# An attention and expert kernel on eight cores: another order of its items, all normalising on VectorE, and 26 of 64 idle matmuls left out

## The chip, the cores and the metric

The kernel runs on all 8 cores of one Trainium2 chip, without any exchange between them. Four cores share one of the two sequences, and each of them owns 256 of its 1,024 tokens. The metric is the device time of the slowest core, in microseconds (us). The median of three executions before the change is 108.03 us (107.88, 108.03, 109.35). A difference of under about 2% is called no change here.

## The reference

```python
x = L0_attn_summaries                      # 2 x 1024 x 128, float32
# layer 1: single head of width 128, causal, only the 8 largest scores of a row are kept
h = _layernorm(x); q, k, v = h @ Wq + bq, h @ Wk + bk, h @ Wv + bv
scores = einsum('bnd,bmd->bnm', q, k) / sqrt(128) + causal
attn = softmax(where top_k(scores, 8) keeps, else -inf)
x = x + (attn @ v) @ Wo + bo
# layer 2: y = _layernorm(x); x = x + ffn(y)
h = _rms(y, n1_w)                          # 16 heads of 8, q and k normalised per head, causal softmax
y = y + attention(h) @ wo.T                # its first 32 columns set to 0
xf = _rms(y, n2_w)                         # 4 experts, the 2 best of each token weighted
y + sum_e wts_e * expert_e(xf)             # its first 32 columns set to 0
```

## The kernel before, in words

A core works on all 8 tiles of 128 tokens of its sequence up to the keys and values of the second layer, and from there on its own 256 tokens alone. Nothing is scheduled on the chip: the string SCHEDULE is one list of items (kind, number, and behind @ the PSUM bank), and each engine runs through that list and takes the items that are its own, in that order. An item waits on semaphores for what it needs and for its bank. So the list sets the order on every engine, and between engines only the semaphores do. SIDE tells for kinds that more than one engine can do which engine does each number (v VectorE, p GpSimd, a ScalarE). IDLE tells how many matmuls on a tile of zeros each idle item issues, and what event it waits for; they compute nothing.

The items by stage, with their lines in the profile:

- Normalising: `ln` and `agg` (L822, L827) take mean and variance on VectorE, `root` (L585, L587) the power -0.5 on GpSimd, `xn` (L489) subtracts and scales a tile. Tiles come in blocks of 2, 2 and 4. `xT` (TensorE, L1073) transposes a block, `fold` (L1129 to L1134) multiplies the weights together, `q` (L1139) and `vo` (L1145) are projections, with ScalarE copying out of PSUM: `takeX` L708, `takefold` L700 to L704, `takeq` L714, `takevo` L717.
- Top-8 attention, for tile n over n + 1 key tiles: `scores` (L1155, L1157), `top` (L833, the 8 largest), `choose` (L839, marks them in repl), `negm` (L644, GpSimd), `exp` (L726, L727), `select` (zeroes all others: L847 on VectorE, L675 on GpSimd), `turn` (L1163, transposes), `takeT` (L734), `av` (L1170), `rden` and `x1` (L851, L858: the new row of x), `stats` and `z` (L862, L866), `bias` (L662, L666).
- Second layer, in groups of two tiles g = 0 to 3: `zroot` (L639, L641, GpSimd: scale, then a power), `zc` (L495, centre and scale two tiles), `zT`, `takez`, `kq` (L1185), `v` (L1192), `takekq` (L750, L751), `rms` (five small steps L875 to L887), `kn` (L504, L508), then the numbers are split into three bfloat16 parts (`hi` L760, `r1` L514, `mid` L763, `lo` L519 and L520, `more` L900 and L901, `moreh` L526), transposed (`keyT`, `qT`, L1201) and copied (`takeK` L531, `takeQ` L545). `pads` (L619 to L621) clears the space around these parts, `values` (L624) and `lower` (L626 to L631) are other memsets, all on GpSimd.
- Maxima of the second attention: `m` (L1223, L1225) and `mr` (L911), `most` (L652, L654), `qT2` (L1209). Then `s2` (L1239, L1244), `e2` (L785) and `v2` (L1254). `y` (L918 to L927) normalises the core's own rows.
- Experts: `hb` (L1287), `act` (L804 to L808), `down` (L1297), `out` (L1064), and small steps on VectorE for the weights.

Of the kernel before, what the change touches and what calls it, by code (L numbers as in the profile page):

```python
# [169 lines left out]
stats.1 takeT.2 turn.2@5 z.0 top.4 scores.5@0 choose.4 negm.4 zroot.0 exp.4 turn.3@4 top.5 scores.6@2 nqk.0 zc.0 negm.5 select.4 choose.5 takeT.3  # L170
zT.0@7 scores.7@5 takez.0 top.6 exp.5 choose.6 negm.6 select.5 av.2@4 exp.6 av.3@7 top.7 turn.4@0 takeT.4 rden.2 x1.2 kq.0@2 rden.3 negm.7 x1.3 bias.1
choose.7 vo.1@4 takekq.0 v.0@7 takevo.1 stats.2 turn.5@0 stats.3 exp.7 z.1 rms.0 zroot.1 av.4@2 select.6 rms.1 select.7 zc.1 idle.2@4 rden.4 turn.6@3
x1.4 takeT.5 zT.1@5 seed.0 av.5@2 takeV.0 takez.1 takeT.6 kq.1@0 rden.5 x1.5 turn.7@6 rms.2 stats.4 takekq.1 stats.5 rms.3 rms.4 z.2 av.6@3 takeT.7
rms.5 zroot.2 rms.6 kn.0 seed.1 zc.2 hi.0 av.7@1 rms.7 kn.1 rms.8 rms.9 rden.6 moreh.0 r1.0 x1.6 mid.0 stats.6 zT.2@0 rden.7 v.1@3 takez.2 x1.7 pads.2
stats.7 hi.1 kq.2@0 lo.0 takeV.1 more.0 takekq.2 r1.1 qT.0@3 z.3 keyT.0@5 moreh.1 zroot.3 mid.1 rms.10 keyT.1@0 takeK.0 v.2@6 rms.11 more.1 lo.1
takeQ.0 seed.2 takeK.1 kn.2 qT.1@7 rms.12 keyT.2@3 rms.13 zc.3 keyT.3@5 takeK.2 rms.14 takeQ.1 m.0@0 takeK.3 idle.3@4 mr.0 idle.4@7 most.0 zT.3@7 hi.2
m.1@2 takeV.2 r1.2 takez.3 m.2@5 mr.1 moreh.2 pads.3 kq.3@7 mid.2 qT2.0@0 mr.2 takekq.3 m.3@3 lo.2 takeQ2.0 rms.15 lower.0 m.4@6 more.2 most.1 rms.16
mr.3 qT.2@0 seed.3 most.2 keyT.4@1 keyT.5@2 takeK.4 rms.17 mr.4 v.3@4 kn.3 qT2.1@3 qT2.2@5 takeV.3 rms.18 takeQ2.1 takeQ2.2 m.5@6 takeK.5 rms.19
idle.5@4 takeQ.2 s2.0@3 e2.0 s2.1@1 mr.5 most.3 hi.3 m.6@3 e2.1 r1.3 s2.2@5 mr.6 mid.3 m.7@1 qT2.3@0 lo.3 mr.7 v2.0@7 takeQ2.3 m.8@3 e2.2 moreh.3
most.4 s2.3@1 more.3 m.9@5 mr.8 e2.3 keyT.6@0 qT.3@1 mr.9 takeK.6 keyT.7@4 takeQ.3 v2.1 takeK.7 v2.2 most.5 v2.3 s2.4@5 e2.4 y.0 m.10@0 sums.0 m.11@3  # L180
mr.10 e2.5 s2.5@6 v2.4@2 mr.11 m.12@0 qT2.4@5 m.13@6 mr.12 takeQ2.4 s2.6@3 e2.6 v2.5 mr.13 s2.7@0 e2.7 m.14@4 m.15@0 mr.14 v2.6 most.6 back.0@3 mr.15
qT2.5@7 v2.7 takeQ2.5 m.16@4 inverse.0 sums.1 m.17@0 e2.8 heads.0 mr.16 s2.8@6 s2.9@2 mr.17 m.18@4 e2.9 v2.8@7 mr.18 m.19@0 most.7 qT2.6@2 mr.19
s2.10@5 takeQ2.6 m.20@3 e2.10 back.1@2 mr.20 s2.11@0 v2.9 e2.11 s2.12@5 inverse.1 m.21@3 heads.1 y.1 e2.12 aoT.0@0 mr.21 s2.13@1 v2.10 e2.13 v2.11
e2.14 s2.14@3 s2.15@1 s2.16@5 root.3 v2.12 e2.15 v2.13 e2.16 y.2 v2.14 s2.17@1 takeA.0 s2.18@3 sums.2 e2.17 root.4 v2.15 qT2.7@5 proj.0@0 e2.18
s2.19@1 x2.0 s2.20@6 takeQ2.7 e2.19 v2.16@0 v2.17 base.0 e2.20 s2.21@1 x2.1 s2.22@3 v2.18 e2.21 v2.19 e2.22 s2.23@6 s2.24@1 x2.2 v2.20 sums.3 e2.23
# [1192 lines left out]
```

## Time and profile before

| | |
|---|---|
| median of three executions | 108.03 us (107.88 to 109.35) |
| the profiled execution, its own time | 107.71 us |
| its span on the slowest core (core 2) | 105.9 us |
| spans of the eight cores | 104.1 to 105.9 us |
| busy on core 2: PE, VectorE, ScalarE, GpSimd | 96.0, 82.4, 73.5, 41.4 us |

The page of the profile shows one execution on its slowest core. Busy times are shares of the span; the 40 slices cut the span into pieces of 2.65 us. The chain of waits is followed back from the last instruction. The timeline gives the instructions of a stretch: start, duration, engine, line, operation, output and inputs, and in brackets the idle time of the engine ahead of it, with what ended it. Instructions of the same form are merged into one row, so that the duration is that of the merged piece. PEld is TensorE's weight load.

### The profile page before, as it was taken

What the parts mean: (1) busy time and instruction counts of PE and PEld (TensorE: products, weight loads), DVE (VectorE), ACT (ScalarE), POOL (GpSimd) and SP (SyncE); (2) the same over time, 40 slices, a digit from 0 to 9 for tenths busy, and PEclk for the clock granted to TensorE, in tenths of its full rate; (3) what the DMA queues carried; (4) which work ended last, traced back from release to release, by engine and by line L of the source; (5) the groups of instructions that cost most, each with busy time, mean ns of one, the idle gap of its engine ahead of it and who ended that gap; (6) DMA issues with size and microseconds to landing.
All of it is one profiled execution on the core that took longest, in us unless ns stands there. A gap on an engine that the chain in (4) does not pass through costs nothing.

```text
span 105.9 us, 3037 instructions; the slowest of 8 cores (104.1 to 105.9 us)
## 1 busy us (share of the span) xinstructions
PE 96.0 (91%) x1134; PEld 73.6 (69%) x1134; DVE 82.4 (78%) x258; ACT 73.5 (69%) x160; POOL 41.4 (39%) x104
## 2 busy tenths in 40 slices
...
PEclk9999999999997599999999999999999999999999
...
DMA packets 2383, 4.18 MB, mean 39 GB/s; under 512 B 320, under 2 KB 1856, under 8 KB 2368
## 3 DMA queue, kind: packets, MB, share of 16 engines
...
## 4 chain that ended last, share of the span: by engine, by line
PE 44%; DVE 25%; POOL 10%; issue 9%; ACT 7%; DMA 3%; DVEq 0%; POOLq 0%
PE ps L1287 8%; PE ps L1254 8%; DVE mx L911 7%; PE ps L1223 6%; PE ps L1201 4%; PE ps L1239 4%; DVE repl L839 4%; DMA xs<-in_x 3%; PE ps L1170 3%; POOL sm L587 2%; ACT pt L785 2%; PE ps L1225 2%; PE ps L1073 2%; POOL tmp L489 2%; POOL zr L641 2%
## 5 line engine op out<-in xcount | busy, mean ns | idle before, releaser
L911 DVE TENSOR_REDUCE mx<-ps 128x1 f32<-128x768 f32 (+3 forms) x22 | 23.9, 1120 | 1.5 <-PE ps L1225 1.4
L785 ACT ACTIVATE pt<-ps 128x512 f32<-128x512 f32 (+3 forms) x30 | 19.2, 686 | 2.6 <-PE ps L1244 1.4
L1223 PE MATMUL ps<-kst,qst 128*128 128x512 bf16 (+1 forms) x48 | 13.3, 346 | 1.1 <-ACT pt L785 0.7
L1254 PE MATMUL ps<-pt,vg 128*32 128x128 f32 (+3 forms) x240 | 11.5, 301 | 0.0
L652 POOL CAST pad<-mx 128x8 bf16<-128x8 f32 x8 | 2.4, 301 | 20.6 <-DVE mx L911 20.6
L1170 PEld LDWEIGHTS ps<-vo,pselT 128*128 128x128 f32 x72 | 9.8, 215 | 1.0 <-issue 0.6
L1170 PE MATMUL ps<-vo,pselT 128*128 128x129 f32 x72 | 10.4, 302 | 0.0
L1155 PE MATMUL ps<-xT,qT 128*128 128x512 f32 (+3 forms) x24 | 9.1, 496 | 0.2 <-ACT qT L714 0.2
L531 ACT COPY kst<-ps 128x1024 bf16<-128x1024 bf16 x8 | 7.9, 1011 | 1.9 <-PE ps L1201 1.8
L1239 PEld LDWEIGHTS ps<-qst,kst 64*128 64x128 bf16 x240 | 5.4, 94 | 5.0 <-DVE mx L911 1.4
L1239 PE MATMUL ps<-qst,kst 64*128 64x64 bf16 (+3 forms) x240 | 8.2, 196 | 0.6 <-ACT kst L531 0.6
L1225 PE MATMUL ps<-cst,identb 128*128 128x256 bf16 x32 | 8.4, 272 | 0.0
L675 POOL TENSOR_TENSOR psel<-prob,repl 128x512 f32<-128x512 f32 (+3 forms) x4 | 7.0, 1744 | 2.7 <-ACT prob L727 2.7
L833 DVE MAX8 m<-ps 128x8 f32<-128x128 f32 (+7 forms) x8 | 6.0, 754 | 2.1 <-PE ps L1157 2.1
L1254 PEld LDWEIGHTS ps<-pt,vg 128*32 128x32 f32 x240 | 5.5, 108 | 2.4 <-ACT pt L785 0.6
L1117 PE MATMUL ps<-idle 128*128 128x128 bf16 x60 | 6.1, 278 | 1.1 <-DVE idle L813 1.0
L727 ACT ACTIVATE prob<-ps,negm 128x128 f32<-128x128 f32 (+7 forms) x8 | 5.9, 735 | 1.8 <-DVE repl L839 1.0
L1223 PEld LDWEIGHTS ps<-kst,qst 128*128 128x128 bf16 x48 | 3.6, 97 | 5.0 <-ACT pt L785 1.3
L1201 PE MATMUL ps<-identb,pad 128*128 128x128 bf16 x96 | 6.0, 219 | 1.0 <-POOL pad L520 0.6
L555 ACT COPY qst<-ps 64x256 bf16<-64x256 bf16 x12 | 4.4, 367 | 3.5 <-PE ps L1209 3.5
L1201 PEld LDWEIGHTS ps<-identb,pad 128*128 128x128 bf16 x96 | 5.5, 98 | 1.7 <-POOL pad L520 0.8
L1073 PE MATMUL ps<-ident,tmp 128*128 128x128 f32 x16 | 3.6, 297 | 3.4 <-DVE tmp L495 2.3
...
## 6 DMA issues: line engine op xcount, KB each, us to landing
...
```

What stands on the lines that cost most here:

```text
L531: copy(kst[:, :, t * P:(t + 1) * P], bank_of("keyT", t).bitcast(BF16).rearrange("p (n k) -> p n k", n=PAIRS)).then_inc(side_signal("takeK" ...
L675: pool.tensor_tensor(psel[:, n % 2, 0:wdt], prob[:, n % 2, 0:wdt], repl[:, n % 2, 0:wdt], ALU.subtract).then_inc(side_signal("select", n), 1)
L785: nc.scalar.activation(pt[:, n % NPT, :, :, 0:wdt], two("s2", n, 2 * CH).rearrange("p (a n q) -> p a n q", a=2, n=4)[:, :, :, 0:wdt], ACT. ...
L911: v.tensor_reduce(mx[:, g, p:p + np_], two("m", n, np_ * keys).rearrange("p (n k) -> p n k", n=np_), AX_X, ALU.max, negate=True).then_inc( ...
L1155: last = mm(bank[:, 0:wdt], qT[:, n * P:(n + 1) * P], xT[:, k0:k0 + wdt], start=True, stop=not diag)
L1170: last = mm(bank_of(what, n)[:, 0:D + 1], pselT[:, n % 2, kb * P:(kb + 1) * P], vo[:, kb, :], start=(kb == 0), stop=(kb == n))
L1201: last = nc.tensor.transpose(bb[:, p * P:(p + 1) * P], pad[:, g, AT[i] + 2 * SLOT * p:AT[i] + 2 * SLOT * (p + 1)], identb[:])
L1223: last = mm(both[:, at:at + wdt], ql, kst[:, p + i, k0:k0 + wdt], start=True, stop=not diag)
L1225: last = mm(both[:, at + wdt - 2 * P:at + wdt], identb[:], mask_q, start=False, stop=True)
L1239: last = mm(banks[:, a, i, 0:half], kst[rr, p, kb * P:(kb + 1) * P], ql, start=(i == 0), stop=not diag, skip_group_check=True)
L1254: last = mm(bank[32 * i:32 * i + 32, :, at:at + half], vg[:, kb, 4 * quad + i, :], pt[:, n % NPT, :, i, 0:half], start=first, stop=final)
L1287: last = mm(bank_of(what, n)[:, 0:P], wt, rr, start=(q == 0), stop=(q == nr - 1))
```

## The change

The new list holds the same items, each once, apart from four idle items that are gone: in IDLE only the first 30 matmuls and one lot of 8 are left, 38 in all instead of 64. `xn.6` and `xn.7` go from GpSimd to VectorE. The order differs throughout, and with it many bank numbers. No instruction's shape changes.

```diff
-IDLE = [(30, None, 0), (8, "ln_step", 2), (8, "agg_done", 2), (6, "xn_ready", 1), (4, "xT_done", 1), (4, "q_done", 1)]
+IDLE = [(30, None, 0), (8, "ln_step", 2)]
-SIDE = {"xn": "vvvvvvpp",
+SIDE = {"xn": "vvvvvvvv",
 SCHEDULE = """
-idle.0@7 pads.0 values.0 ln.0 root.0 ln.1 agg.0 ln.2 ln.3 agg.1 xn.0 idle.1@0 root.1 xn.1 fold.0@1 xn.2 xT.0@3 takefold.0 fold.1@7 takeX.0 xn.3 xT.1@4
+idle.0@1 root.0 ln.0 ln.1 agg.0 ln.2 ln.3 agg.1 xn.0 root.1 fold.0@2 xn.1 xT.0@7 xn.2 takefold.0 idle.1@5 takeX.0 takeq.0 q.0@2 xn.3 ln.4 fold.1@5
...
-            events = {"ln_step": ln_step, "agg_done": agg_done, "xn_ready": side_done["xn", "v"], "xT_done": xT_done, "q_done": q_done}
+            events = {"ln_step": ln_step}
```

On GpSimd, from `bias.1` (L666) on. Before:

```order
L666 TENSOR_TENSOR xq<-xq,bvo 128x512
L639 TENSOR_SCALAR zr<-mv 128x2
L641 TENSOR_TENSOR zr<-zr,half 128x2
L675 TENSOR_TENSOR psel<-prob,repl 128x1024
L639 TENSOR_SCALAR zr<-mv 128x2
L641 TENSOR_TENSOR zr<-zr,half 128x2
L495 TENSOR_SCALAR tmp<-xs,mv,zr 128x128 x2
L504 TENSOR_TENSOR kq<-kq,inv 128x384
L508 TENSOR_TENSOR kq<-kq,nqk 128x128
L619 MEMSET pad 128x16x7 x3
```

Now (the three memset rows stand three times in a row, for `pads.1`, `pads.2` and `pads.3`):

```order
L666 TENSOR_TENSOR xq<-xq,bvo 128x512
L639 TENSOR_SCALAR zr<-mv 128x2
L641 TENSOR_TENSOR zr<-zr,half 128x2
L675 TENSOR_TENSOR psel<-prob,repl 128x1024
L619 MEMSET pad 128x16x7 x3
L620 MEMSET pad 128x16
L621 MEMSET pad 128x2x16x2
```

`zroot.1` is still directly ahead of `select.7` (L675) on this queue; the fifteen memsets of three pads items now come right behind it. Further on, `zroot.3` and one pads item stood between `kn.1` (L504, L508) and `lo.1` (L519, L520); now `lo.1` comes right behind `kn.1`.

On VectorE, from the statistics of tiles 2 and 3 on. Before:

```order
L862 BN_STATS st<-xs 128x6 x2
L866 BN_AGGR mv<-st 128x2 x2
L875 TENSOR_REDUCE val<-sq 128x48
L847 SCALAR_TENSOR_TENSOR psel<-repl,prob 128x896
L879 TENSOR_SCALAR val<-val 128x48
L495 TENSOR_SCALAR tmp<-xs,mv,zr 128x128 x2
L851 RECIPROCAL rden<-ps 128x1
```

Now:

```order
L862 BN_STATS st<-xs 128x6 x2
L875 TENSOR_REDUCE val<-sq 128x48
L866 BN_AGGR mv<-st 128x2 x2
L879 TENSOR_SCALAR val<-val 128x48
L847 SCALAR_TENSOR_TENSOR psel<-repl,prob 128x896
L851 RECIPROCAL rden<-ps 128x1
L495 TENSOR_SCALAR tmp<-xs,mv,zr 128x128 x2
```

`z.1` (L866), for which `zroot.1` waits, has moved behind `rms.0` (L875), and `rden.4` (L851) ahead of `zc.1` (L495), which waits for `zroot.1`.

On TensorE, in the same place, from `v.0` (L1192) to `zT.1` (L1073). Before:

```order
L1192 MATMUL ps<-w,zTs 128x128 x2
L1163 MATMUL ps<-xq,psel 128x128 x6
L1170 MATMUL ps<-vo,pselT 128x129 x5
L1117 MATMUL ps<-idle 128x128 x8
L1163 MATMUL ps<-xq,psel 128x128 x7
L1073 MATMUL ps<-ident,tmp 128x128 x2
```

Now:

```order
L1192 MATMUL ps<-w,zTs 128x128 x2
L1170 MATMUL ps<-vo,pselT 128x129 x5
L1163 MATMUL ps<-xq,psel 128x128 x13
L1073 MATMUL ps<-ident,tmp 128x128 x2
L1170 MATMUL ps<-vo,pselT 128x129 x6
```

The eight idle matmuls are gone, and `turn.5` (six of the thirteen transposes of L1163) now runs behind `av.4` (L1170).

## Rows read from the trace of the kernel before

**Rows 1.** Page, busy time and slices: engine, busy us, share, instructions.
```profile
PE 96.0 (91%) x1134; PEld 73.6 (69%) x1134; DVE 82.4 (78%) x258; ACT 73.5 (69%) x160; POOL 41.4 (39%) x104
...
PEclk9999999999997599999999999999999999999999
```

**Rows 2.** Spans and mean granted clock of two cores.
```profile
core 1: 104.1 us, clock 1.000
core 2: 105.9 us, clock 0.984
```

**Rows 3.** Timeline of core 2, 27.4 to 36.2 us (start, us, what).
```profile
27.43 0.82 PE L1163 MATMUL ps<-xq,psel 128*128 128x128 f32 x6
...
27.95 0.52 DVE L875 TENSOR_REDUCE val<-sq 128x48 f32<-128x384 f32 x1
...
28.08 1.28 PE L1170 MATMUL ps<-vo,pselT 128*128 128x129 f32 x10
...
28.39 1.08 DVE L847 SCALAR_TENSOR_TENSOR psel<-repl,prob 128x896 f32<-128x896 f32 x1
28.40 1.65 POOL L641 TENSOR_TENSOR zr<-zr,half 128x2 f32<-128x2 f32 x1
28.71 1.11 ACT L727 ACTIVATE prob<-ps,negm 128x1024 f32<-128x1024 f32 x1
...
30.02 2.34 POOL L675 TENSOR_TENSOR psel<-prob,repl 128x1024 f32<-128x1024 f32 x1
30.08 2.62 DVE L495 TENSOR_SCALAR tmp<-xs,mv,zr 128x128 f32<-128x128 f32 x2 [0.51 <-POOL zr L641]
...
32.84 0.41 PE L1073 MATMUL ps<-ident,tmp 128*128 128x128 f32 x2 [2.26 <-DVE tmp L495]
33.21 2.95 PE L1170 MATMUL ps<-vo,pselT 128*128 128x129 f32 x12
```

**Rows 4.** Timeline of core 1, the same `av.5`.
```profile
32.96 1.61 PE L1170 MATMUL ps<-vo,pselT 128*128 128x129 f32 x12
```

**Rows 5.** Timeline of core 2, 10 to 27.4 us.
```profile
10.44 0.58 DVE L489 TENSOR_SCALAR tmp<-xs,mv,sm 128x128 f32<-128x128 f32 x2
...
10.53 0.97 PEld L1145 LDWEIGHTS ps<-wvo,xT 128*128 128x128 f32 x8 [0.22 <-issue]
...
10.91 2.01 POOL L489 TENSOR_SCALAR tmp<-xs,mv,sm 128x128 f32<-128x128 f32 x2
...
14.26 0.70 DVE L833 MAX8 m<-ps 128x8 f32<-128x512 f32 x1 [1.30 <-PE ps L1157]
...
17.87 0.80 DVE L833 MAX8 m<-ps 128x8 f32<-128x640 f32 x1
...
26.14 1.22 DVE L839 MATCH_REPLACE8 repl<-m,ps 128x1024 f32<-128x1024 f32 x1
```

**Rows 6.** Timeline of core 7, memsets beside a copy on VectorE.
```profile
40.76 0.44 POOL L619 MEMSET pad<- 128x112 f32 x3
...
40.88 0.40 DVE L900 COPY pad<-pad 128x256 bf16<-128x256 bf16 x1
```

**Rows 7.** Timeline of core 2, 42.8 to 45 us.
```profile
42.80 0.22 DVE L900 COPY pad<-pad 128x256 bf16<-128x256 bf16 x1
...
43.88 0.52 ACT L763 CAST pad<-kq 128x384 bf16<-128x384 f32 x1
...
44.18 0.78 POOL L641 TENSOR_TENSOR zr<-zr,half 128x2 f32<-128x2 f32 x1
```

**Rows 8.** Timeline of core 2, idle matmuls and the matmul behind them.
```profile
4.50 0.77 PEld L1117 LDWEIGHTS ps<-idle 128*128 128x128 bf16 x8 [0.40 <-DVE st L822]
...
48.12 0.65 PEld L1117 LDWEIGHTS ps<-idle 128*128 128x128 bf16 x10
...
49.15 0.10 PEld L1223 LDWEIGHTS ps<-kst,qst 128*128 128x128 bf16 x1 [0.21 <-ACT kst L531]
```

**Rows 9.** Timeline of core 2, the maxima of six `mr` items.
```profile
65.81 6.34 DVE L911 TENSOR_REDUCE mx<-ps 128x1 f32<-128x1024 f32 x6 [0.50 <-PE ps L1225]
```

More of the change, by code:

```diff
@@ L170 @@
[L170 to L185, printed above, removed]
@@ L194 @@
-down.4@2 glu.3 out.3 down.5@1 out.4 down.6@7 out.5 down.7@6 out.6 out.7
+idle.0@1 root.0 ln.0 ln.1 agg.0 ln.2 ln.3 agg.1 xn.0 root.1 fold.0@2 xn.1 xT.0@7 xn.2 takefold.0 idle.1@5 takeX.0 takeq.0 q.0@2 xn.3 ln.4 fold.1@5
+ln.5 ln.6 xT.1@6 ln.7 scores.0@3 agg.2 takeX.1 scores.1@4 takefold.1 root.2 top.0 q.1@2 choose.0 top.1 vo.0@6 takeq.1 choose.1 negm.0 negm.1 xn.4
+scores.2@5 xn.5 takevo.0 xn.6 xT.2@2 exp.0 xn.7 top.2 exp.1 scores.3@1 takeX.2 select.0 negm.2 select.1 choose.2 turn.0@7 turn.1@0 bias.0 takeT.0
@@ new lines @@
+q.2@3 top.3 exp.2 takeT.1 choose.3 av.0@2 takeq.2 av.1@0 rden.0 negm.3 x1.0 lower.0 scores.4@6 exp.3 rden.1 select.2 values.0 x1.1 turn.2@3 stats.0
+takeT.2 select.3 stats.1 scores.5@0 top.4 z.0 choose.4 negm.4 nqk.0 exp.4 scores.6@2 zroot.0 top.5 zc.0 negm.5 turn.3@4 select.4 choose.5 takeT.3
+zT.0@7 scores.7@5 takez.0 top.6 exp.5 choose.6 negm.6 pads.0 av.2@4 select.5 av.3@7 exp.6 top.7 turn.4@0 takeT.4 rden.2 rden.3 kq.0@2 x1.2 x1.3 negm.7
+bias.1 vo.1@3 choose.7 takekq.0 v.0@7 takevo.1 stats.2 stats.3 exp.7 rms.0 av.4@2 z.1 rms.1 select.6 zroot.1 turn.5@0 rden.4 zc.1 turn.6@3 takeT.5
@@ new lines @@
+select.7 x1.4 zT.1@6 seed.0 av.5@0 takez.1 rms.2 takeV.0 takeT.6 kq.1@5 pads.1 rden.5 x1.5 turn.7@1 takekq.1 stats.4 pads.2 stats.5 rms.3 z.2 pads.3
+av.6@4 rms.4 takeT.7 kn.0 zroot.2 rms.5 hi.0 zc.2 av.7@7 rms.6 r1.0 seed.1 mid.0 rms.7 rden.6 rms.8 moreh.0 rms.9 x1.6 kn.1 zT.2@1 rden.7 v.1@4
+takez.2 x1.7 lo.0 takeV.1 kq.2@3 hi.1 more.0 stats.6 keyT.0@5 takekq.2 r1.1 moreh.1 mid.1 stats.7 qT.0@3 rms.10 takeK.0 lo.1 v.2@2 z.3 rms.11 keyT.1@1
+more.1 seed.2 zroot.3 takeK.1 takeQ.0 keyT.2@4 keyT.3@7 rms.12 kn.2 takeK.2 rms.13 qT.1@3 rms.14 zc.3 m.0@5 takeK.3 takeQ.1 mr.0 hi.2 most.0 zT.3@7
@@ new lines @@
+m.1@3 takez.3 r1.2 m.2@0 mr.1 mid.2 m.3@6 takeV.2 most.1 moreh.2 mr.2 v.3@2 kq.3@4 takeV.3 takekq.3 mr.3 qT2.0@2 lo.2 qT2.1@1 takeQ2.0 m.4@3 rms.15
+takeQ2.1 more.2 most.2 rms.16 mr.4 keyT.4@6 seed.3 kn.3 qT.2@2 takeK.4 keyT.5@0 rms.17 qT2.2@1 rms.18 takeK.5 rms.19 s2.0@6 takeQ2.2 m.5@4 takeQ.2
+e2.0 s2.1@0 mr.5 m.6@2 most.3 hi.3 v2.0@7 e2.1 r1.3 s2.2@5 mr.6 mid.3 m.7@0 e2.2 v2.1 lo.3 mr.7 qT2.3@2 m.8@3 takeQ2.3 most.4 more.3 m.9@5 moreh.3
+s2.3@1 mr.8 keyT.6@0 e2.3 keyT.7@1 mr.9 takeK.6 qT.3@3 takeQ.3 takeK.7 v2.2 v2.3 s2.4@5 most.5 sums.0 e2.4 m.10@0 m.11@3 mr.10 qT2.4@7 s2.5@5 takeQ2.4
```

25 lines of the change are left out of this document (14 added, 11 removed).

## The prediction

> **What bounds the kernel now.** I read the busy shares first. No engine is full over the whole span: PE 91%, VectorE 78%, ScalarE 69% [rows 1], and the busy time of PE is modelled, so stages have to be told apart. Then I read the cores: core 2 took 105.9 us at a mean granted clock of 0.984, core 1 took 104.1 us at 1.000 [rows 2]. The slices place this lower clock in one spot, from about 32 to 37 us [rows 1]. The chain of waits says which engine each stretch belongs to: up to 30 us mostly VectorE (`top` and `choose` of one tile after the other), then a hole, from 33 to 47 us a chain that changes engines at each step, from 65 to 73 us VectorE again (six `mr` in a row without a gap, 6.34 us, [rows 9]), and from 74 us on nearly all TensorE.
>
> The timeline shows the hole. On VectorE `select.6` (L847) runs from 28.39 to 29.47. GpSimd's power of `zroot.1` (L641) starts beside it at 28.40 and takes 1.65 us, where the same operation takes 0.78 us at 44.18 [rows 3, 7]. It ends at 30.05. At 30.02 GpSimd goes on to `select.7` (L675, 2.34 us), at 30.08 VectorE starts `zc.1` (L495), whose two tiles take 2.62 us together, while two such operations take 0.58 us [rows 3, 5]. Each of the two engines has stood still for the length of the other's instruction. TensorE has nothing to do for 2.26 us until `zc.1` is done, and on core 2 the granted clock then falls to half, that is to 1.2 GHz: `av.5` takes 2.95 us there and 1.61 us on core 1 [rows 3, 4]. So this one place costs some 2.0 us for the stall (2.62 - 0.58) and another 1.3 us on each core whose clock falls. The slowest core is one of those.
>
> **Part 1, the front up to `choose.7`.** `xn.6` and `xn.7` took GpSimd 2.01 us, to 12.92, and the transposes of block 2 waited for them; on VectorE two such take 0.58 us [rows 5]. VectorE had the room: it stood idle for 1.30 us ahead of `top.3` [rows 5]. So the most to gain is 1.30 - 0.58 = 0.72 us. Against that, `vo.0` (0.97 us of weight loads, [rows 5]) now comes ahead of `scores.2` and `xT.2`, and its copy on ScalarE comes ahead of `exp.0`, which `select.0` needs. `z.0` returns behind `top.4`. I take 0.4 us, the middle of 0 and 0.72; a loss up to 0.3 isn't excluded, as `top.2` now starts behind both `vo.0` and four `xn`. From `top.4` (17.87) to the end of `choose.7` (27.36) VectorE is full and its work is the same [rows 5], so the 0.4 us is carried along. **-0.4 us**, bounds -0.7 and +0.3. The 1.7 us or so of memsets of `pads.0`, `values.0` and `lower.0`, now between GpSimd's other items, fall into its idle time (it is busy 41.4 of 105.9 us, [rows 1]); if that cover were gone they would delay `select.3` or `select.5` by up to 1 us.
>
> **Part 2, the hole.** `z.1` now stands behind `rms.0`, which takes 0.52 us [rows 3]. `zroot.1`'s power starts 0.5 us later against `choose.7`, falls again beside `select.6`, and ends some 0.58 us behind it (30.05 - 29.47, as now). `select.6` itself comes 0.5 us later, having `rms.0`, `z.1` and `rms.1` ahead of it. So `zroot.1` is ready at 30.05 - 0.4 + 0.5 = 30.15. Is `select.7` free to start then? Its `exp.7` ended at 29.82 (28.71 + 1.11, [rows 3]) and now ends about 0.4 earlier; `turn.5`, for which it also waits, ends about 29.6 by my walk: the two together took 1.28 + 0.82 us, from 27.43 to 29.36 in the other order [rows 3], and they now start some 0.1 us later, as `av.4` has to wait for its copied `vo` first. Both are ready before `zroot.1`. GpSimd goes on in its own queue, VectorE has to get a semaphore from it, and that cost it 0.06 us in the trace (30.02 against 30.08). So the planner's list may put `zc.1` ahead of `select.7`, but nothing on the chip does, and the stall of 2.0 us stays. **+0.1 us.** `idle.2` is gone, but `turn.5` behind `av.4` takes its place in time; the hole itself grows from 2.26 to about 2.7 us, and on one core or another the clock falls as before. I cost that at nothing, since the slowest core pays the 1.3 us already.
>
> Behind `select.7` GpSimd now has fifteen memsets instead of nothing. The nearest row is a copy of `more` (L900) on core 7 beside three such memsets: 0.40 us, against 0.22 us without them [rows 6, 7]. So a memset delays such a VectorE operation by about 0.18 us. `zc.1` has two tiles: **+0.2 us**, bounds 0 and 0.45 (both wait for a whole group of three, 0.44 us together).
>
> The Trainium skill, page "SBUF — State Buffer", section "SBUF: two separate sides", calls the port pair that VectorE and GpSimd share an exclusive lock, taken for a whole instruction by whichever starts first. By that rule a memset of GpSimd would hold up `zc.1` too; the sum would be as above if VectorE gets its turn after one memset, and that of the slower rival below if it doesn't.
>
> **Part 3, 33 to 47 us.** `kn.0` no longer waits behind `rms.5`, but group 1 ends this stretch: TensorE needs `lo.1` before the last key and query transposes. `lo.1` was held by `zroot.3`, whose power ends at 44.96 while `mid.1` (L763) was done at 44.40: about 0.5 us [rows 7], and it is out of the way now. **-0.5 us**, bounds 0 (`zc.2` and `kn.1`, later by the 0.3 us of part 2, hold it instead) and -0.6 (with `pads.2`, one more thing that stood ahead of it).
>
> **Part 4, the idle matmuls.** At 48.12 ten of them took 0.65 us, but the matmul behind them was released by `takeK` on ScalarE at 49.15 [rows 8]. ScalarE's copies hide them: **0**, bounds 0 and -0.3.
>
> **Part 5, from 50 us on.** `mr` needs VectorE and is full from 65.81 on, released there by TensorE after 0.50 us of idle time [rows 9]. One `v2` item, about 0.25 us of TensorE, is moved out from ahead of it: **-0.2 us**, bounds +0.5 and -0.7. `y.0` is moved out of the maxima too, but sat in front of that idle time, so it gives nothing. The rest is TensorE at work without pause, the same matmuls in another order: 0, with half a microsecond either way for waits that the order makes or ends.
>
> **The sum**: -0.4 + 0.1 + 0.2 - 0.5 - 0.2 = -0.8 at face value. Parts 1 and 3 are gains of single chains that have neighbours nearly as late (ScalarE's `takeK` copies end just ahead of the maxima), so I count half of it, -0.4. Against the profiled execution's 107.71 us (its span of 105.9 and 1.8 around it) that is 107.3. The median of the runs stands 0.3 us above that execution, so I predict **107.6 us**.
>
> **Rival A, the hole closes (faster).** If `select.7` is still waiting for `turn.5` or `exp.7` when the power ends, `zc.1` goes first. For it: `turn.5` is now behind `av.4`, and the list itself puts `zc.1` ahead of `select.7`. Against: both are ready 0.6 us too early by the walk above. It would take away 2.0 us, and with TensorE idle for a few tenths only the clock would not fall, 1.3 us more on the slowest core: 107.6 - 3.3 = 104.3.
>
> **Rival B, the memsets (slower).** VectorE's `zc.1` doesn't get its turn between GpSimd's memsets but behind them. The first three memsets of a pads item take 0.44 us [rows 6], so I put an item at 0.6 and the three at 1.8 us. TensorE would be idle for 4.5 us, and the clock would fall on all cores. It decides if `zc.1` starts its second tile over 1 us after `select.7` ends. 107.6 - 0.2 + 1.8 = 109.2, and up to 1.3 us more if the low clock lasts longer: 110.3 for the slowest core. Against it: the copy on core 7 waited for part of a group only [rows 6].
>
> **Rival C, a cold start (slower, small).** The eight idle matmuls at 4.50 us ran at 96 ns each, those at 48.12 at 65 ns [rows 8], so TensorE is not at full pace at the start. Now these eight run behind `xT.0`, after a pause of about 0.9 us. If full pace came one lot of items later, `q.0` to `scores.2` would take up to a microsecond more: 108.3.
>
> **How the numbers follow.** My forecast 0.65, with its own range 106.3 to 109.0 from the bounds above; A 0.14; B 0.12; C 0.09. The range for 8 in 10 is 105.7 to 109.5: it leaves out A, part of B, and little of the rest. Faster by over 2% (under 105.9) is A and the edge of the forecast, 0.19; slower by over 2% (over 110.2) the worse half of B and a little of the others, 0.10; within 2%, about what a measurement of this kernel can tell from no change, 0.71.
>
> **What would show it.** Part 1: `choose.7` ends at about 26.95. Part 2: L675 with 1,024 columns and L495 start within 0.1 us of each other near 30.1, and the two tiles of L495 take 2.7 to 3 us; the clock falls on some cores behind it. A would show as L495 at 0.6 us, and all cores near 104 us; B as L495 over 4 us. Part 3: L519 on GpSimd directly behind `mid.1`, and the first `m` (L1223) at least 0.2 us earlier than before. C: slow L1139 and L1155 before 10 us. The prediction is wrong if the maxima (L911) or the last TensorE stage is interrupted by new waits of more than half a microsecond, which I cannot see in the list.

## The result, and the profile after

The changed kernel takes 111.16 us (median of four executions, 110.6 to 111.29). The kernel before stands at 107.95 us (107.69 to 109.35) with a fourth execution counted. The ratio is 1.0296, with a 95% interval of 1.0246 to 1.0346: about 3.2 us slower. In some executions of either kernel one die runs over 1% longer at a lower clock, and the ratios leave these slower ones out. The forecast was 107.6 us, with a range up to 109.5, so it missed.

One number of the title and of the section on the change has to be put right. The lots in IDLE of the kernel before add up to 60 matmuls (30 + 8 + 8 + 6 + 4 + 4), and its trace shows 60 of them on each core, against 38 now. So 22 of 60 are gone, not 26 of 64.

The page of the changed kernel, busy time and two rows of the slices (40 slices of 2.73 us here), to be read against [rows 1]:

```profile
PE 96.1 (88%) x1105; PEld 74.8 (68%) x1112; DVE 85.2 (78%) x260; ACT 73.6 (67%) x160; POOL 39.3 (36%) x102
...
PE   6959999999823999978888998989999999999991
PEclk9999999999996559999999999999999999999999
```

Busy times are nearly those of before: VectorE has 2.8 us more, GpSimd 2.1 less. Still the span is 3.4 us longer. TensorE has a hole in the eleventh to thirteenth slice (8, 2, 3), and the low clock behind it takes three slices (6, 5, 5) instead of two. Mean clocks of two cores, to be read against [rows 2]:

```profile
core 2: 109.3 us, clock 0.966
core 5: 109.0 us, clock 0.967
```

All eight cores show a mean clock of 0.984 or less. Before, three of eight did.

The timeline of core 2 at the hole, to be read against [rows 3] (start, us, engine, what, in brackets the idle time ahead and what ended it):

```profile
28.44 1.09 DVE L847 SCALAR_TENSOR_TENSOR psel<-repl,prob 128x896 f32<-128x896 f32 x1
28.53 1.05 POOL L639 TENSOR_SCALAR zr<-mv 128x2 f32<-128x2 f32 x1 [0.84 <-DVE mv L866]
...
29.66 0.72 POOL L641 TENSOR_TENSOR zr<-zr,half 128x2 f32<-128x2 f32 x1
...
30.36 2.34 POOL L675 TENSOR_TENSOR psel<-prob,repl 128x1024 f32<-128x1024 f32 x1
30.42 4.03 DVE L495 TENSOR_SCALAR tmp<-xs,mv,zr 128x128 f32<-128x128 f32 x2 [0.82 <-POOL zr L641]
...
32.64 0.46 POOL L619 MEMSET pad<- 128x112 f32 x3
...
34.15 0.16 POOL L621 MEMSET pad<- 128x64 bf16 x1
...
34.60 0.66 PE L1073 MATMUL ps<-ident,tmp 128*128 128x128 f32 x2 [3.84 <-DVE tmp L495]
```

`select.7` (L675) and `zc.1` (L495) start 0.06 us apart, as before and as forecast. But `zc.1` now takes 4.03 us, where it took 2.62: it ends at 34.45, and the last of the fifteen memsets at 34.31. TensorE waits 3.84 us instead of 2.26. Both tiles stand still together: taken singly, the first runs in the trace from 30.42 to 34.38, the second ends 0.07 us behind it.

The granted clock of TensorE on core 2 behind the hole (stretch; its length, busy time of PE, PEld, DVE, ACT, POOL, then the clock; the last two numbers of a row are DMA):

```profile
32.00:34.00 2.00, 0.00 (x0) 0.00 (x0) 2.00 (x2) 0.00 (x0) 2.00 (x14) 0.91 0.00 0
34.00:36.00 2.00, 1.40 (x7) 1.44 (x8) 0.82 (x4) 0.71 (x3) 0.30 (x4) 0.50 0.02 5
36.00:38.00 2.00, 2.00 (x11) 2.00 (x11) 0.13 (x1) 0.95 (x2) 0.00 (x0) 0.50 0.02 7
38.00:40.00 2.00, 2.00 (x12) 2.00 (x11) 1.90 (x10) 0.85 (x2) 0.72 (x2) 0.50 0.06 16
40.00:42.00 2.00, 2.00 (x17) 2.00 (x16) 0.91 (x3) 1.26 (x3) 1.89 (x3) 0.88 0.00 0
```

A second place is new. On VectorE, around the first maxima, before (the first `m` starts at 47.36):

```profile
46.37 0.60 DVE L495 TENSOR_SCALAR tmp<-xs,mv,zr 128x128 f32<-128x128 f32 x2
...
48.43 1.23 DVE L911 TENSOR_REDUCE mx<-ps 128x4 f32<-128x1024 f32 x1 [0.46 <-PE ps L1225]
```

and now (the first `m` starts at 50.00):

```profile
49.69 0.21 DVE L887 SCALAR_TENSOR_TENSOR inv<-scr,inv 128x48 f32<-128x48 f32 x1
49.82 1.13 DVE L495 TENSOR_SCALAR tmp<-xs,mv,zr 128x128 f32<-128x128 f32 x2
49.98 0.89 POOL L504 TENSOR_TENSOR kq<-kq,inv 128x384 f32<-128x384 f32 x1 [0.54 <-DVE inv L887]
...
50.98 0.86 DVE L545 COPY qst<-ps 64x512 bf16<-64x512 bf16 x2
...
51.87 1.23 DVE L911 TENSOR_REDUCE mx<-ps 128x4 f32<-128x1024 f32 x1
```

`zc.3` runs beside `kn.2` (L504) of GpSimd and takes 1.13 us, `takeQ.1` (L545) waits behind it, and the first `mr` (L911) behind both, 1.87 us after the first `m`. Before, that distance was 1.07 us.

And the start differs from core to core. TensorE's weight loads on core 2:

```profile
7.78 0.55 PEld L1139 LDWEIGHTS ps<-xT,wqk 128*128 128x128 f32 x2
8.41 0.76 PEld L1133 LDWEIGHTS ps<-w 128*128 128x128 f32 x2
```

and on core 7:

```profile
7.29 0.30 PEld L1139 LDWEIGHTS ps<-xT,wqk 128*128 128x128 f32 x2 [0.25 <-issue]
7.61 0.41 PEld L1133 LDWEIGHTS ps<-w 128*128 128x128 f32 x2
```

The same loads run at nearly half the pace on core 2. Six of eight cores show such slow loads behind 6.5 us, none did before. What lies behind it is again the granted clock. A core's record of the clock in the trace holds nothing ahead of its first rise to full, and the views show 1.00 there. On core 2 it begins at 9.75 us, just behind the last slow load, and on cores 3 to 6 at 9.0 to 10.2. On the two cores without slow loads it begins at 4.37 and 5.04. On core 1 it begins at 3.76, and then shows half the clock from 7.2 to 10.6 us.

From these rows core 2, the slowest in both profiles, can be accounted for up to its last `out`. The points are starts of instructions in the timelines: the first `scores` (L1155), the end of `choose.7` (L839), `zT.1` (L1073), the first `m` (L1223), the first `mr` (L911), the end of the last `out` (L1064).

| stretch of core 2, us | before | after | difference |
|---|---|---|---|
| to `scores.0` | 8.96 | 9.95 | +0.99 |
| to the end of `choose.7` | 18.40 | 17.50 | -0.90 |
| to `zT.1` (the hole) | 5.48 | 7.15 | +1.67 |
| to the first `m` | 14.52 | 15.40 | +0.88 |
| to the first `mr` | 1.07 | 1.87 | +0.80 |
| to the end of the last `out` | 55.52 | 55.42 | -0.10 |
| sum | 103.95 | 107.29 | +3.34 |

### The profile page after: what moved, and what is told of

The parts are those of the page before. It is cut to its first block and busy times, and to the rows that moved or that the text cites. A ratio compares the mean times of both kernels' runs of the same rounds, so it can differ in the third digit from the quotient of the medians.

```text
span 109.3 us, 2979 instructions; the slowest of 8 cores (107.3 to 109.3 us)
## 1 busy us (share of the span) xinstructions
PE 96.1 (88%) x1105; PEld 74.8 (68%) x1112; DVE 85.2 (78%) x260; ACT 73.6 (67%) x160; POOL 39.3 (36%) x102
## 3 DMA queue, kind: packets, MB, share of 16 engines
HBM read 3.72 MB, written 0.13 MB: 35 GB/s over the span
## 5 line engine op out<-in xcount | busy, mean ns | idle before, releaser
L911 DVE TENSOR_REDUCE mx<-ps 128x1 f32<-128x768 f32 (+3 forms) x22 | 23.9, 1122 | 2.2 <-PE ps L1225 2.0
L1223 PE MATMUL ps<-kst,qst 128*128 128x512 bf16 (+1 forms) x41 | 11.4, 339 | 1.3 <-ACT pt L785 0.4
L1170 PEld LDWEIGHTS ps<-vo,pselT 128*128 128x128 f32 x72 | 9.9, 216 | 1.3 <-issue 1.1
L1170 PE MATMUL ps<-vo,pselT 128*128 128x129 f32 x72 | 10.4, 302 | 0.3 <-ACT vo L717 0.3
L1155 PE MATMUL ps<-xT,qT 128*128 128x512 f32 (+3 forms) x24 | 9.1, 495 | 0.0
L1073 PE MATMUL ps<-ident,tmp 128*128 128x128 f32 x16 | 3.5, 318 | 5.3 <-DVE tmp L495 3.8
L808 ACT ACTIVATE hid<-ps 128x128 f32<-128x128 f32 x22 | 5.8, 278 | 2.3 <-PE ps L1287 2.2
L675 POOL TENSOR_TENSOR psel<-prob,repl 128x512 f32<-128x512 f32 (+3 forms) x4 | 7.0, 1742 | 0.7 <-ACT prob L727 0.6
L734 ACT COPY pselT<-ps 128x128 f32<-128x128 f32 (+7 forms) x8 | 5.1, 641 | 2.7 <-PE ps L1163 2.6
L1223 PEld LDWEIGHTS ps<-kst,qst 128*128 128x128 bf16 x48 | 3.8, 97 | 4.2 <-issue 1.0
L495 DVE TENSOR_SCALAR tmp<-xs,mv,zr 128x128 f32<-128x128 f32 x6 | 5.8, 1267 | 0.8 <-POOL zr L641 0.8
```

The lines of the kernel that those rows point to most:

```text
L675: pool.tensor_tensor(psel[:, n % 2, 0:wdt], prob[:, n % 2, 0:wdt], repl[:, n % 2, 0:wdt], ALU.subtract).then_inc(side_signal("select", n), 1)
L911: v.tensor_reduce(mx[:, g, p:p + np_], two("m", n, np_ * keys).rearrange("p (n k) -> p n k", n=np_), AX_X, ALU.max, negate=True).then_inc( ...
L1155: last = mm(bank[:, 0:wdt], qT[:, n * P:(n + 1) * P], xT[:, k0:k0 + wdt], start=True, stop=not diag)
L1170: last = mm(bank_of(what, n)[:, 0:D + 1], pselT[:, n % 2, kb * P:(kb + 1) * P], vo[:, kb, :], start=(kb == 0), stop=(kb == n))
L1223: last = mm(both[:, at:at + wdt], ql, kst[:, p + i, k0:k0 + wdt], start=True, stop=not diag)
```

## The experiments

Three theories, each for one part of the loss. **Theory 1**: `zc.1` waits for the memsets, and the longer hole keeps the clock down longer. **Theory 2**: `zc.3` meets `kn.2` and delays the first `mr`. **Theory 3**: the slow start comes from TensorE's pauses in the new order. The rivals stand with each run. All ratios are to the kernel before, timed in the same sessions.

### The pads items back at their old places in the new list

```diff
-turn.1@0 bias.0 takeT.0
+turn.1@0 bias.0 pads.1 takeT.0
...
-kq.1@5 pads.1 rden.5 x1.5 turn.7@1 takekq.1 stats.4 pads.2 stats.5 rms.3 z.2 pads.3
+kq.1@5 rden.5 x1.5 turn.7@1 takekq.1 stats.4 stats.5 rms.3 z.2
...
-kn.1 zT.2@1
+kn.1 pads.2 zT.2@1
...
-hi.2 most.0 zT.3@7
+hi.2 most.0 pads.3 zT.3@7
```

> The changed kernel, with pads.1, pads.2 and pads.3 (15 memsets on GpSimd) back at their places of before: behind bias.0, behind kn.1 and behind most.0. Theory 1 (the memsets hold the ports that zc.1 on VectorE needs, one after the other without a gap): L495 of zc.1 goes from 4.03 us to about 2.6 us, TensorE's wait from 3.84 to about 2.4 us, and the median from 111.2 to 109.0 to 109.7. Theory 2 (the memsets only happen to lie beside zc.1, which waits for something else): L495 stays near 4 us and the time within 0.5 us of 111.2.

Measured: 110.45 us median, but spread from 108.13 to 111.55, so no ratio can be drawn from it. In its profile (108.13 us) all cores kept the full clock, and the hole took 5.74 us on every core instead of 7.15. From `zT.1` to the first `m` at full clock it took 12.59 us. But from `top.4` to `choose.7` it now took 11.2 us on all cores instead of 9.5, for another collision. Core 4:

```profile
20.63 1.94 DVE L495 TENSOR_SCALAR tmp<-xs,mv,zr 128x128 f32<-128x128 f32 x2 [0.29 <-POOL zr L641]
...
20.95 1.53 POOL L675 TENSOR_TENSOR psel<-prob,repl 128x640 f32<-128x640 f32 x1
```

In the changed kernel the same `zc.0` takes 0.60 us (from 20.56 on core 4), and `select.4` starts only at 21.32, behind it. With `pads.1` ahead of them, `select.3` and `zroot.0` come about half a microsecond later on GpSimd, measured from `top.4`, so `zc.0` is still at work when `exp.4` lets `select.4` go. So the part on the hole is borne out, and the run's time says little: what was gained at one place was lost at another.

### The memsets moved in the kernel before

```diff
-... choose.3 pads.1 ... x1.7 pads.2 ... moreh.2 pads.3
-select.7 zc.1
+select.7 pads.1 pads.2 pads.3 zc.1
```

> The kernel before, with only its pads.1, pads.2 and pads.3 moved to directly behind select.7 on GpSimd, as in the change. Theory 1: L495 of zc.1 goes from 2.62 to about 4.2 us, TensorE's wait from 2.26 to about 3.8, the granted clock falls on all eight cores, and the median goes from 107.95 to 109.5 to 111. Theory 2: no change, 107.5 to 108.5.

Measured: 110.06 us, ratio 1.0164 (1.0092 to 1.0237). Core 2:

```profile
30.06 4.03 DVE L495 TENSOR_SCALAR tmp<-xs,mv,zr 128x128 f32<-128x128 f32 x2 [0.51 <-POOL zr L641]
...
33.79 0.15 POOL L621 MEMSET pad<- 128x64 bf16 x1
...
34.23 0.41 PE L1073 MATMUL ps<-ident,tmp 128*128 128x128 f32 x2 [3.67 <-DVE tmp L495]
```

This one move makes the same 4.03 us on all eight cores, and the clock falls on all eight (0.968 to 0.984). It makes about half of the loss.

### One pads item there instead of three

```diff
-... choose.3 pads.1 av.0@4
+... choose.3 av.0@4
-select.7 zc.1
+select.7 pads.1 zc.1
```

> The kernel before, with pads.1 alone directly behind select.7 (five memsets, not fifteen); pads.2 and pads.3 stay. Theory 1 in its strong form (zc.1 waits until GpSimd has issued all memsets queued behind select.7): L495 takes 2.62 + a third of 1.41 = 3.1 us for its two tiles, and zT.1 starts 3.3 us behind the end of zroot.1. Rival (the hold is of a fixed length, or ends at the first free moment): 2.7 us as with none, or about 4 as with fifteen. The time is 108.0 to 109.0.

Measured: 108.57 us, ratio 1.0014 (0.997 to 1.0058). Core 2:

```profile
30.59 2.96 DVE L495 TENSOR_SCALAR tmp<-xs,mv,zr 128x128 f32<-128x128 f32 x2 [0.51 <-POOL zr L641]
...
33.25 0.15 POOL L621 MEMSET pad<- 128x64 bf16 x1
```

2.96 us on all eight cores. With none, five and fifteen memsets `zc.1` takes 2.62, 2.96 and 4.03 us, and with five and fifteen it ends 0.15 us after the last memset ends (33.55 and 33.40; 34.09 and 33.94). Another item of five adds 0.53 us, the distance between two items in the timeline. So the hold on `zc.1` isn't of a fixed length, it lasts until GpSimd's queue runs out of memsets that are free to go.

### The memsets made to wait, in the changed kernel

```diff
                 elif what == "pads":
+                    if n == 1:
+                        pool.wait_ge(side_done["zc", "v"], 2)
```

> The changed kernel, with the first memset of pads.1 waiting until zc.1 is done. Only select.7 can then hold zc.1. Theory 1 (of the wait of zc.1, the part beyond select.7 is due to the queue of memsets): the two tiles of L495 take 2.6 us instead of 4.03, zT.1 starts at most 2.9 us behind the end of zroot.1 instead of 4.2, the clock falls for a shorter time on the slowest core, and the time is 109.0 to 110.0 (111.2 for the change). Rival (the memsets only fill a time in which something else holds zc.1, select.7's longer traffic or bias.1): L495 stays near 4 us and the time near 111.2.

Measured: 108.77 us, ratio 1.0052 (1.0015 to 1.0089), so 2.4% less than the changed kernel. Core 2 (lines stand two higher: L621 is the memset L619, L643 the power L641):

```profile
29.08 2.62 DVE L495 TENSOR_SCALAR tmp<-xs,mv,zr 128x128 f32<-128x128 f32 x2 [0.75 <-POOL zr L643]
31.76 0.46 POOL L621 MEMSET pad<- 128x112 f32 x3 [0.40 <-DVE tmp L495]
```

The hole is back to 5.74 us, and from `zT.1` to the first `m` it takes 14.2 us where the clock falls and 12.59 on core 5, where it doesn't. In the changed kernel it takes 13.9 us on three cores and about 15.4 on five. Against full clock in the same order a fall cost 1.3 to 1.7 us behind the short hole. Behind the long one it cost 1.3 to 1.4 on three cores and 2.7 to 2.9 on five, where the low clock lasted 6.8 us instead of 3.4. The memsets thus cost 1.41 us directly and up to 1.2 more through the clock: most of the loss. How long the clock stays down isn't set by the hole alone, though. With the memsets moved in the old order TensorE stood still nearly as long (3.67 us), and only one core of eight stayed down for 6.8 us. Nor is it set by the hole alone whether the clock falls: behind the same hole of 5.74 us it falls here on seven cores, and fell on none in the profile of the first experiment. Why wasn't found.

### `zc.1` first, in the kernel before and in the changed kernel

```diff
                     pool.wait_ge(exped, n + 1)
+                    if n == 7:
+                        pool.wait_ge(side_done["zc", "v"], 2)
```

> The kernel before, with one wait more on GpSimd: select.7 starts only when zc.1 is done on VectorE. If the hole at 30 us is worth what it seems (2.0 us of standing still, and 1.3 us of low clock on the slowest core): L495 takes 0.6 us, no core's clock falls at 32 to 37 us, all cores are near 102 to 103 us and the median is 104.5 to 105.5. If something else is nearly as late (select.7 now ends 0.6 us later, and turn.7 and av.7 behind it), half of it: 106 to 107.

> The changed kernel, with select.7 waiting on GpSimd until zc.1 is done. Theory 1 (the whole hole is the port, and the lower clock of all eight cores follows from the hole): L495 takes 0.6 us, zT.1 starts under 1 us behind the end of zroot.1, no core's clock falls at 33 to 40 us, and the time falls by 3.5 (hole) and some 1.0 to 1.5 (clock) to 106.2 to 107.2. Against the kernel before with the same wait (105.7) it then stands 0.5 to 1.5 us worse, which is what the start and the order around the first maxima cost. Rival (the missing idle matmuls make the clock fall by themselves): the hole closes but cores still show 0.5 in places, and the time stays over 108.

Measured on the kernel before: 105.66 us, ratio 0.9742 (0.9687 to 0.9796). On the changed kernel: 106.25 us, ratio 0.9841 (0.9761 to 0.992). The former on core 2 (this kernel's lines behind the added two stand two higher):

```profile
30.04 0.60 DVE L495 TENSOR_SCALAR tmp<-xs,mv,zr 128x128 f32<-128x128 f32 x2 [0.51 <-POOL zr L641]
...
30.78 2.36 POOL L677 TENSOR_TENSOR psel<-prob,repl 128x1024 f32<-128x1024 f32 x1 [0.77 <-issue]
...
30.80 0.41 PE L1075 MATMUL ps<-ident,tmp 128*128 128x128 f32 x2 [0.25 <-DVE tmp L495]
```

Two lines close the hole in both: `zc.1` takes 0.60 us, `zT.1` starts 3.48 us behind `choose.7` in the old order and 3.72 in the new (which has `rms.0` in front of `z.1`), and no clock falls there. But not all of it is won. From `zT.1` to the first `m` it now takes 13.4 us in the new order, where it took 12.59 at full clock. `select.7`, 0.75 us later, now stands in another operation's way. Core 2 of the changed kernel with this wait (L885 is a small multiplication of `rms`):

```profile
29.64 2.35 POOL L677 TENSOR_TENSOR psel<-prob,repl 128x1024 f32<-128x1024 f32 x1 [0.77 <-DVE tmp L495]
...
29.95 2.10 DVE L885 TENSOR_TENSOR scr<-inv 128x48 f32<-128x48 f32 x1 [0.19 <-ACT inv L758]
...
31.93 0.45 POOL L619 MEMSET pad<- 128x112 f32 x3
```

Elsewhere on this core L885 takes 0.2 us. Here it ends 0.06 us behind `select.7`, on all eight cores, although fifteen memsets stand right behind `select.7` on GpSimd as they did in the changed kernel. So a VectorE operation that waits for `select.7` doesn't always wait for the memsets too. Whether L885 or the later `select.7` itself is what makes the 13.4 us wasn't followed.

Closing the hole in the changed kernel took 4.4% off its time, and that without any further idle matmul: the lower clock came from the hole. What is left against the old order with the same wait is 1% of the time. The new order still loses at the start, at the first `mr` (+0.80) and 0.25 us ahead of `zT.1`; its gain up to `choose.7` stands against that.

### `zc.3` ahead of the last `rms` step

```diff
-keyT.3@7 rms.12 kn.2 takeK.2 rms.13 qT.1@3 rms.14 zc.3 m.0@5
+keyT.3@7 rms.12 kn.2 takeK.2 rms.13 qT.1@3 zc.3 rms.14 m.0@5
```

> The kernel of the run before, with zc.3 ahead of rms.14 on VectorE, so that kn.2 of GpSimd cannot start until zc.3 is done. Theory 2 (zc.3 and kn.2 meet, zc.3 takes 1.13 instead of 0.6 us, and takeQ.1 and mr.0 wait behind it): L495 at 0.6 us, from the first m (L1223) to the first mr (L911) 1.1 to 1.5 us instead of 1.87, and 0.3 to 0.5 us less in all. Rival (another wait takes its place, ScalarE's takeK being last): the first mr comes no earlier and the time is the same.

This is on top of the changed kernel with `zc.1` first. Measured: 105.25 us, ratio 0.9718 (0.964 to 0.9795). Core 2:

```profile
45.42 0.60 DVE L495 TENSOR_SCALAR tmp<-xs,mv,zr 128x128 f32<-128x128 f32 x2
...
45.93 0.20 DVE L889 SCALAR_TENSOR_TENSOR inv<-scr,inv 128x48 f32<-128x48 f32 x1
46.16 0.86 DVE L545 COPY qst<-ps 64x512 bf16<-64x512 bf16 x2
46.21 0.85 POOL L504 TENSOR_TENSOR kq<-kq,inv 128x384 f32<-128x384 f32 x1 [0.94 <-DVE inv L889]
...
47.05 1.23 DVE L913 TENSOR_REDUCE mx<-ps 128x4 f32<-128x1024 f32 x1
```

`kn.2` needs the result of L889, so it can no longer start beside `zc.3`. The distance from the first `m` to the first `mr` goes from 1.87 to 1.21 us. `kn.2` now starts beside a copy out of PSUM (L545, 0.86 us for two), and neither is the slower for it. Theory 2 holds. The median fell by 1.0 us, of which this place explains 0.66; where the rest comes from wasn't followed.

### The start

Three runs on theory 3. First the second idle item alone, back ahead of `fold.0` in the changed kernel:

```diff
-root.1 fold.0@2 xn.1 xT.0@7 xn.2 takefold.0 idle.1@5 takeX.0
+root.1 idle.1@5 fold.0@2 xn.1 xT.0@7 xn.2 takefold.0 takeX.0
```

> The changed kernel, with its eight idle matmuls (idle.1) back in front of fold.0, so that TensorE starts as in the kernel before. Theory 3 (the change makes TensorE start at its lower pace on most cores): scores.0 starts at 9.0 us or earlier on all cores instead of 9.2 to 10.0 on six of them, choose.7 ends up to 1.4 us earlier, and the median is 109.8 to 110.4. Theory 4 (the early delay is absorbed by the time of the hole): scores.0 earlier, but the median within 0.4 us of 111.2.

Measured: 111.67 us, ratio 1.026 (1.0159 to 1.0362), no gain. Three cores still had slow loads behind 6.5 us, core 0 (109.9 us, the slowest) to 13.7 us, where its record of the clock begins:

```profile
8.17 0.76 PEld L1133 LDWEIGHTS ps<-w 128*128 128x128 f32 x2
...
9.66 0.55 PEld L1155 LDWEIGHTS ps<-xT,qT 128*128 128x128 f32 x2
```

Then, on top of the kernel of the section before, more of them, so that they fill the pauses:

```diff
-IDLE = [(30, None, 0), (8, "ln_step", 2)]
+IDLE = [(34, None, 0), (14, "ln_step", 2)]
-root.1 fold.0@2 xn.1 xT.0@7 xn.2 takefold.0 idle.1@5 takeX.0
+root.1 fold.0@2 idle.1@5 xn.1 xT.0@7 xn.2 takefold.0 takeX.0
```

> The kernel of the run before, with 34 instead of 30 matmuls in the first idle item and 14 instead of 8 in the second, which comes directly behind fold.0. Theory 3 (the slow pace of TensorE up to 8 to 10 us on most cores comes from its pauses at 4.1 to 4.4 and 5.3 to 6.5 us): at most two of eight cores show weight loads of 0.5 us or more behind 6.5 us, choose.7 ends 0.5 to 1.4 us earlier on the slowest core, and the time is 0.5 to 1.2 us below the run before. Rival (the pace is settled by something that isn't TensorE's own activity): as many cores stay slow, and xT.0 comes 0.3 us later for the additional matmuls, so the time is 0.2 us more.

Measured: 104.3 us, ratio 0.964 (0.9565 to 0.9715). Seven cores of the profiled execution stand at 101.5 to 102.5 us. On core 5 `xT.0` (here L1075, and the idle matmuls L1119) came later, after a pause, and that core ran slowly to 12 us and took 104.6:

```profile
5.19 1.03 PEld L1119 LDWEIGHTS ps<-idle 128*128 128x128 bf16 x14
7.42 0.33 PEld L1075 LDWEIGHTS ps<-ident,tmp 128*128 128x128 f32 x2 [1.21 <-issue]
...
9.28 0.55 PEld L1136 LDWEIGHTS ps<-w 128*128 128x128 f32 x2
```

Last, 20 instead of 14, and `fold.1` back in the pause between `xT.0` and `q.0`:

```diff
-(14, "ln_step", 2)
+(20, "ln_step", 2)
-xT.0@7 xn.2 takefold.0 takeX.0 takeq.0 q.0@2 xn.3 ln.4 fold.1@5
+xT.0@7 fold.1@5 xn.2 takefold.0 takeX.0 takeq.0 q.0@2 xn.3 ln.4
```

> The best kernel so far (104.3 us: the changed kernel with select.7 behind zc.1, zc.3 ahead of rms.14, and 34 and 14 idle matmuls), with fold.1 back between xT.0 and q.0, where TensorE waits 0.71 us for takeX.0, and 20 instead of 14 idle matmuls behind fold.0. Theory 3 (pauses of TensorE at the start make it slow): no core shows weight loads of 0.5 us or more behind 6.5 us, except one whose input comes late; scores.0 starts 0.3 us earlier on the others; 103.7 to 104.2 us. Rival: copies on ScalarE set scores.0, and nothing changes: 104.3; or the six more matmuls hold xT.0 up, and it is 0.3 slower.

Measured: 104.51 us, ratio 0.9619 (0.9566 to 0.9673), the same as the run before. All cores stand at 101.8 to 102.8 us, none with slow loads behind 6.5 us. `scores.0` didn't come earlier, as if the idle matmuls now cost what the pause did.

One profile of eight cores is a small sample, since the pace at the start varies from core to core without any edit. Counted over all profiles of this study, cores with weight loads of two matmuls at 0.45 us or more behind 6.5 us: 2 of 48 in the six kernels with the old start, 24 of 40 in the five with the new start, 3 of 8 with the idle item alone moved, 1 of 16 with more idle matmuls. The executions that weren't profiled say the same: in the two kernels with more idle matmuls 1 of 64 cores took more than 102.8 us, in the kernel of the section before 20 of 40. That bears theory 3 out as to what has to be done. How the pauses do it is less clear. The idle item's place alone didn't bring the time back (1.026 against 1.0296): the new order also has `fold.1` behind `q.0`. And the length of the pause doesn't tell the slow cores from the others: in the changed kernel cores 3 and 6 were slow after 0.77 and 0.87 us ahead of `xT.0`, core 7 was not after 1.22.

### The idle matmuls left out, alone

```diff
-IDLE = [(30, None, 0), (8, "ln_step", 2), (8, "agg_done", 2), (6, "xn_ready", 1), (4, "xT_done", 1), (4, "q_done", 1)]
+IDLE = [(30, None, 0), (8, "ln_step", 2)]
```

(Further down in the list `idle.2` to `idle.5` are dropped, 22 matmuls.)

> The kernel before, without its idle matmuls behind 28 us (8, 6, 4 and 4 in number), all else the same. This is the part of the change that leaves matmuls out, alone. My theory (they lie in the shadow of waits and hold no clock): 107.7 to 108.5, no difference from before, and the clock falls at the hole on as many cores as the hole makes it, three to eight. Rival (the eight of idle.2 just ahead of the hole keep the clock up on most cores, and without them it falls on all eight): spans of all cores 105.5 to 106.5 with a clock of 0.984 or less, and 108.5 to 109.5.

Measured: 109.06 us, ratio 1.004 (1.0001 to 1.008). The clock fell at the hole on six cores. On two (core 4, for the second time, and core 0) it fell at 59 us, where `idle.5` used to stand. Core 4, two stretches of 2 us (busy time of PE, then the clock):

```profile
58.00:60.00 2.00, 1.49 (x15) 0.84 0.00 0
60.00:62.00 2.00, 1.87 (x15) 0.50 0.00 0
```

Before, the same core showed a clock of 1.00 in both. From the first `mr` to the end these two cores take 56.8 us, the other six 55.5. So these matmuls weren't quite free: 0.4% in the ratio, just clear of its interval. Over all its executions 11 of 80 cores had a mean clock of 0.97 or less, against 3 of 200 in the kernel before. In the changed list no core shows that later fall.

### The two tiles on VectorE, alone

```diff
-SIDE = {"xn": "vvvvvvpp",
+SIDE = {"xn": "vvvvvvvv",
-negm.1 xn.6 xn.5 exp.1
+negm.1 xn.5 xn.6 exp.1
```

> The kernel before, with xn.6 and xn.7 on VectorE instead of GpSimd, all else the same (xn.6 stands behind xn.5 now). This is Part 1 of the prediction alone. My theory: TensorE gets the last transposes of block 2 and with them scores.3 earlier, top.3 starts 0.4 to 0.7 us earlier, and choose.7 ends as much earlier; nothing behind it changes: 107.3 to 107.7 where the kernel before shows 108.0. Rival (VectorE was full enough, and choose.2 and select.0 come later instead): choose.7 ends at the same time or up to 0.3 later.

Measured: 107.82 us, ratio 0.9943 (0.9898 to 0.9988): 0.6 us faster, less than the 2% that count as a change here, but clear of noise. From `scores.0` to the end of `choose.7` seven of eight cores take 17.8 to 18.0 us, where the kernel before takes 18.3 to 18.8. `top.3` to `top.4` takes 3.32 us instead of 3.61, but `top.4` to `choose.7` 10.06 instead of 9.49 on every core. The latter is 9.54 in the changed list, so the new order there is worth half a microsecond more. What holds `choose.7` up is a wait of VectorE ahead of `zc.0`. Core 1:

```profile
19.78 0.60 DVE L495 TENSOR_SCALAR tmp<-xs,mv,zr 128x128 f32<-128x128 f32 x2 [0.42 <-POOL zr L641]
```

`top.4` comes earlier now, but GpSimd's `select.3` and `zroot.0` behind it don't: `zroot.0` ends 3.04 us behind the start of `top.4`, where it ended 2.16 behind it before.

## Why the prediction was wrong

**The step that failed is the price of the memsets in part 2**: "+0.2 us, bounds 0 and 0.45". Measured, it is 1.41 us, three times the upper bound. The nearest row [rows 6] showed a single VectorE operation beside a run of three memsets that had started 0.12 us before it. I took from it that VectorE gets its turn after a memset or after a group. But `zc.1` already waits when the string of fifteen begins, and it waits for them all. Rival B described this with its place, its sign (`zc.1` over 4 us, the clock down on all cores) and its price, 1.8 us for 1.41. It was given 0.12, on the strength of that one row. Its sign had one thing wrong: the second tile doesn't start late, the first is held as long. And the row was no misreading: on core 7 the copy did end ahead of the last memsets, and the fourth took 0.23 us instead of 0.13. It was the wrong row for `zc.1`. What decides which operation gets its turn stays open. L495 and the copy read one tile, L885 reads two and a memset none, and no run varied that. The Trainium skill, page "SBUF — State Buffer", section "SBUF: two separate sides", calls the port pair of the two engines an exclusive lock, taken for a whole instruction. The trace agrees as far as a single instruction goes: the first tile of `zc.1` ended 0.09 us behind `select.7` (32.45 and 32.36) in the kernel before.

**The clock.** I costed the longer hole at nothing, since the slowest core paid 1.3 us already. The fall came as forecast, but on core 2 it lasted from 33.6 to 40.5 us, where before it lasted 3.4 us. That is 1.2 us more on the slowest core: +0.88 in the table, and the 0.32 that the new order gains there. Rival B's clause on a low clock that lasts longer had it at up to 1.3 (its 109.2 and 1.3 make 110.5, not the 110.3 written).

**Rival C, the start**, came true too: +0.99 us to `scores.0` on core 2, and over 2 us between a slow and a fast core up to `choose.7` (27.81 on core 1, 25.75 on core 0). I had priced it at up to 1 us, with 0.7 in its figure of 108.3, and as something that excludes the others. All three losses came together.

**Part 1** was undersized. From `scores.0` to `choose.7` the change gains 0.90 us on core 2, where I took 0.4 and had -0.7 as the bound. The two tiles alone give about 0.6, the order the rest. On core 2 the slow start ate all of it: `choose.7` ends at 27.45, not at 26.95.

**Part 2's walk** was right in its main point: `select.7` and `zc.1` start together, and rival A, that the hole closes by itself, fell. The power of `zroot.1` no longer meets `select.6`: its first step L639 does, and takes 1.05 us, so nothing was won. The end of `zroot.1` against `choose.7` moved by +0.24 us, for which I had 0.5.

**Part 3** had the right sign: at full clock `zT.1` to the first `m` takes 12.91 us before (core 1) and 12.59 with the new order, -0.32 for a forecast of -0.5. The wait named there is gone: `lo.1` (L519) starts 0.08 us behind `mid.1` on core 2 where it started 0.48 behind it. With the hole closed both orders take up to 13.4, so it is a gain only behind a late `zT.1`.

**Parts 4 and 5** looked at idle matmuls, `v2` and `y.0`. From the first `mr` on the trace agrees (-0.10 for -0.2), although leaving out the idle matmuls alone cost 0.4% in the old order, for a forecast of 0. What they missed lies right in front: `zc.3` had moved behind the last `rms` step, whose result lets `kn.2` go, and so into `kn.2`'s time. That is +0.80 us, from the same pair of engines and with the same line L495, and the list showed it.

**The sum** had a slip, and the halving had another. The +0.1 us of part 2 (30.15 against 30.05) already has the 0.4 us of part 1 in it, and the sum takes off the 0.4 once more. Counted once it gives -0.4, halved -0.2, and a forecast of 107.8 us. The reason for halving was the gains of parts 1 and 3, but it was applied to the whole, the memsets included. The gains held (-0.90 and -0.32); what was off were the losses.
